# A three-layer feature-interaction kernel: layer 0 on 128 partitions, another order of the operand loads, a second place for one slice

## What was changed

- Layer 0 uses all 128 partitions: fields 0 to 31 keep three partitions each (96), and the last seven fields take one chunk each, with their rotations on the 32 partitions behind. Loads of `x0_rep` and `x0_rot` are cut into one of 96 and one of 32 rows, so there are six in place of three. The weights are laid out to match.
- `x0_spread` gets four more chunks, so that slice b has one place for even and one for odd tiles; it is loaded two tiles ahead.
- SyncE's order in a turn becomes a, c, d, e, rotations, b, and the write of the gathered rows comes at the end of the turn, for tile t+3 in place of t+2. The write cuts its rows at 80 in place of 64.
- Two small operands of the dense network move into space that is free only at the end, and are loaded there.
- VectorE's loop is unrolled by two, for the two places of slice b.

```diff
-C0_ROWS = [GP] * C0
+C0_ROWS = [P] * C0
+FRONT = FIELDS - C0
+BACK = slice(GROUPS * FRONT, P)
+BACK_ROWS = P - GROUPS * FRONT
+AGAIN = -(-(FRONT + BACK_ROWS - FIELDS) * SAMPLES // SLOTS)
...
-                nc.sbuf_tensor("x0_spread", [P, C1, TILE], F32))
+                nc.sbuf_tensor("x0_spread", [P, C1 + UNIT, TILE], F32))
...
             def load_rotations(t):
-                sp.dma_start(x0_rep[:, :], x0_rows(t, 0, [[TILE, FIELDS], [0, GROUPS], [1, TILE]])
+                sp.dma_start(x0_rep[0:BACK.start, :], x0_rows(t, 0, [[TILE, FRONT], [0, GROUPS], [1, TILE]])
+                             ).then_inc(rep_loaded, 16)
+                sp.dma_start(x0_rep[BACK, :], x0_rows(t, FRONT * TILE, [[TILE, BACK_ROWS], [1, TILE]])
                              ).then_inc(rep_loaded, 16)
                 for unit in ("0a", "0b"):
                     _, c, end = UNITS[unit]
-                    sp.dma_start(x0_rot[:, c:end, :],
-                                 x0_rows(t, c * TILE, [[TILE, FIELDS], [C0 * TILE, GROUPS], [1, (end - c) * TILE]])
+                    n = (end - c) * TILE
+                    sp.dma_start(x0_rot[0:BACK.start, c:end, :],
+                                 x0_rows(t, c * TILE, [[TILE, FRONT], [C0 * TILE, GROUPS], [1, n]])
                                  ).then_inc(rot_loaded[unit], 16)
+                    sp.dma_start(x0_rot[BACK, c:end, :], x0_rows(t, (FRONT + c) * TILE, [[0, BACK_ROWS], [1, n]])
+                                 ).then_inc(rot_loaded[unit], 16)
...
-            def reload(t, half):
-                write_x0(t + 2, half)
-                for letter in SPREAD:
-                    reload_spread(t, letter)
-                reload_rotations(t + 2, half)
+            def reload(t, half, write=True):
+                for letter in "acde":
+                    reload_spread(t, letter, half)
+                reload_rotations(t + 2, half, t)
+                reload_spread(t, "b", half)
+                if write:
+                    write_x0(t + 3, 1 - half)
```

More of the change, by code:

```diff
@@ L23 @@
 GROUPS = P // FIELDS
-GP = GROUPS * FIELDS
 SLOTS = -(-FIELDS * SAMPLES // P)
@@ L30 @@
 C0 = -(-ROTATIONS // GROUPS)
-C0_ROWS = [GP] * C0
+C0_ROWS = [P] * C0
[3 more added lines that the diff above has]
+AGAIN = -(-(FRONT + BACK_ROWS - FIELDS) * SAMPLES // SLOTS)
+assert BACK_ROWS >= C0 - 1 + ROTATIONS and C0 * GROUPS >= ROTATIONS
 C1 = -(-FIELDS // 2)
@@ L49 @@
 SPREAD = {"b": (0, 4), "a": (12, 16), "c": (8, 12), "d": (4, 8), "e": (16, C1)}
+EVEN_B = C1
 SLICE = {"1a": "b", "1b": "a", "1c": "c", "1d": "d", "1e": "e",
@@ L132, in tower @@
         gathered = sb("gathered", [P, 2, SLOTS * DIM])
-        x0_rep = sb("x0_rep", [GP, TILE])
+        x0_rep = sb("x0_rep", [P, TILE])
         prod = sb("prod", [P, RING, UNIT, TILE])
@@ L141, in tower @@
         direct2 = sb("direct2", [P, TILE])
-        w0_sb = sb("w0_sb", [GP, C0, SIZE])
+        w0_sb = sb("w0_sb", [P, C0, SIZE])
         w1_sb = sb("w1_sb", [P, C1 - 1 - SPLIT[1], SIZE])
         w2_sb = sb("w2_sb", [P, C1 - 1 - SPLIT[2], SIZE])
-        w0_hi = sb("w0_hi", [GP, SPLIT[0], SIZE], F32R)
-        w0_lo = sb("w0_lo", [GP, SPLIT[0], SIZE], F32R)
+        w0_hi = sb("w0_hi", [P, SPLIT[0], SIZE], F32R)
+        w0_lo = sb("w0_lo", [P, SPLIT[0], SIZE], F32R)
         w1_hi = sb("w1_hi", [P, SPLIT[1], SIZE], F32R)
@@ L157, in tower @@
         z = sb("z", [P, 2, BATCH])
-        ctx_sb = sb("ctx_sb", [3 * CTX, BATCH])
         wt1_sb = sb("wt1_sb", [P, 2, H1])
-        wt1c_sb = sb("wt1c_sb", [3 * CTX, H1])
         wt2_sb = sb("wt2_sb", [P, M1, H2])
@@ L169, in staged @@
                 "p (c s) -> p c s", s=SIZE)
-        w1_staged, w2_staged, w0b_staged = staged(0, P, SPLIT[1]), staged(1, P, SPLIT[2]), staged(2, GP, C0)
+        w1_staged, w2_staged, w0b_staged = staged(0, P, SPLIT[1]), staged(1, P, SPLIT[2]), staged(2, P, C0)
         ws_staged = staged(3, P, 2)
@@ L176, in tower @@
             x0_rot = passing.enter_context(
-                nc.sbuf_tensor("x0_rot", [GP, C0, TILE], F32))
+                nc.sbuf_tensor("x0_rot", [P, C0, TILE], F32))
             x0_spread = passing.enter_context(
-                nc.sbuf_tensor("x0_spread", [P, C1, TILE], F32))
+                nc.sbuf_tensor("x0_spread", [P, C1 + UNIT, TILE], F32))
         z_hi = sb("z_hi", [P, 2, BATCH], F32R)
@@ L190, in tower @@
         h1_lo1 = sb("h1_lo1", [P, M1, BANK], F32R)
+        ctx_sb = sb("ctx_sb", [3 * CTX, BATCH])
+        wt1c_sb = sb("wt1c_sb", [3 * CTX, H1])
         h1_hi, h1_lo = (h1_hi0, h1_hi1), (h1_lo0, h1_lo1)
@@ L207, in tower @@
         stacked_ps, stacked_ps_end = ps[HALF:P, 7, :], ps[HALF:P, 0, :]
-        rep_ps = ps[0:GP, 3, :]
+        rep_ps = ps[:, 3, :]
         x1 = ps[:, 4, :]
@@ L224, in tower @@
         rep_ready = sem("rep_ready")
+        rows_in_hbm = sem("rows_in_hbm")
         rot_loaded = {unit: sem("rot_loaded_" + unit) for unit in ("0a", "0b")}
@@ L366, in write_x0 @@
                 n = SLOTS * DIM
-                sp.dma_start(x0_rows(tile, 0, [[n, HALF], [FIELDS * TILE, 2], [1, n]]),
-                             gathered[0:HALF, half, :].unsqueeze(1).to_broadcast([HALF, 2, n])).then_inc(x0_written[half], 16)
-                sp.dma_start(x0_rows(tile, HALF * n, [[n, FULL - HALF], [1, n]]), gathered[HALF:FULL, half, :]
+                sp.dma_start(x0_rows(tile, 0, [[n, AGAIN], [FIELDS * TILE, 2], [1, n]]),
+                             gathered[0:AGAIN, half, :].unsqueeze(1).to_broadcast([AGAIN, 2, n])
+                             ).then_inc(x0_written[half], 16)
+                sp.dma_start(x0_rows(tile, AGAIN * n, [[n, FULL - AGAIN], [1, n]]), gathered[AGAIN:FULL, half, :]
                              ).then_inc(x0_written[half], 16)
@@ L380, in load_rotations, with load_spread @@
                     _, c, end = UNITS[unit]
-                    sp.dma_start(x0_rot[:, c:end, :],
-                                 x0_rows(t, c * TILE, [[TILE, FIELDS], [C0 * TILE, GROUPS], [1, (end - c) * TILE]])
+                    n = (end - c) * TILE
+                    sp.dma_start(x0_rot[0:BACK.start, c:end, :],
+                                 x0_rows(t, c * TILE, [[TILE, FRONT], [C0 * TILE, GROUPS], [1, n]])
                                  ).then_inc(rot_loaded[unit], 16)
-            def load_spread(t, letter):
+                    sp.dma_start(x0_rot[BACK, c:end, :], x0_rows(t, (FRONT + c) * TILE, [[0, BACK_ROWS], [1, n]])
+                                 ).then_inc(rot_loaded[unit], 16)
+            def load_spread(t, letter, half):
                 c, end = SPREAD[letter]
+                shift = EVEN_B - c if letter == "b" and half == 0 else 0
                 if end == C1:
@@ L393, in load_spread, with reload_spread, reload_rotations @@
                 for rows, field in ((MIDDLE, c), (slice(0, P // 4), C1 + c), (slice(3 * P // 4, P), C1 + c)):
-                    sp.dma_start(x0_spread[rows, c:end, :],
+                    sp.dma_start(x0_spread[rows, c + shift:end + shift, :],
                                  x0_rows(t, field * TILE, [[0, rows.stop - rows.start], [1, (end - c) * TILE]])
                                  ).then_inc(spread_loaded[letter], 16)
-            def reload_spread(t, letter):
+            def reload_spread(t, letter, half):
+                ahead = 2 if letter == "b" else 1
                 sp.wait_ge(prod_ready, count(FORMED, t, "2" + letter))
-                load_spread(t + 1, letter)
-            def reload_rotations(tile, half):
+                load_spread(t + ahead, letter, (half + ahead) % 2)
+            def reload_rotations(tile, half, turn):
                 sp.wait_ge(x0_written[half], 8 * WRITES * (tile - half + 2))
+                sp.sem_inc(rows_in_hbm, 1)
+                sp.wait_ge(prod_ready, count(FORMED, turn, "0b"))
                 load_rotations(tile)
@@ L411, in _ @@
             for letter in SPREAD:
-                load_spread(0, letter)
+                load_spread(0, letter, 0)
             write_x0(1, 1)
-            for i in range(3):
-                sp.dma_start(ctx_sb[CTX * i:CTX * (i + 1)], ctx_t).then_inc(top_loaded, 16)
-                sp.dma_start(wt1c_sb[CTX * i:CTX * (i + 1)], wt1[2 * P:, :]).then_inc(top_loaded, 16)
             for dst, src in ((wt1_sb[:], wt1[0:2 * P, :].rearrange("(c p) n -> p c n", p=P)),
@@ L420, in _ @@
                 sp.dma_start(dst, src).then_inc(top_loaded, 16)
-            sp.wait_ge(prod_ready, count(FORMED, START, "0b"))
-            reload_rotations(1, 1)
-            def reload(t, half):
-                write_x0(t + 2, half)
-                for letter in SPREAD:
-                    reload_spread(t, letter)
-                reload_rotations(t + 2, half)
[L430 to L434, removed]
+            reload_rotations(1, 1, START)
+            sp.wait_ge(x0_written[1], 16 * WRITES)
+            load_spread(1, "b", 1)
+            write_x0(2, 0)
+            def reload(t, half, write=True):
```

(63 more changed lines are left out.)

## The computation

```python
x0 = inputs                      # [1024, 39, 16], looked up in 39 tables
xk = x0
for idx, (W, b) in enumerate(params):      # three layers of 128 outputs
    z = jnp.einsum('bhd,bkd,hks->bsd', x0, xk, W) + b[None, :, None]
    z = jax.nn.relu(z)
    if idx != n_layers - 1:
        half = z.shape[1] // 2
        xk = z[:, :half, :]                # 64 rows go to the next layer
        direct.append(z[:, half:, :])
    else:
        direct.append(z)
z = jnp.sum(jnp.concatenate(direct, axis=1), axis=-1)
h = jnp.concatenate([z, dense_ctx], axis=1)
h = jnp.maximum(h @ W_top1 + b_top1, 0.0)  # 272 -> 512
h = jnp.maximum(h @ W_top2 + b_top2, 0.0)  # 512 -> 256
y = h @ W_top3
```

## The kernel as it stood

| | us |
|---|---|
| median of 3 runs | 1296.92 |
| lowest, highest | 1295.08, 1301.0 |
| the profiled execution's own time | 1301.74 |
| its span in the profile | 1299.9 |
| TensorE matmul busy | 1229.8 (95%) |
| VectorE busy | 1074.2 (83%) |
| GpSimd busy | 974.2 (75%) |
| ScalarE busy | 625.3 (48%) |

### Profiler output for the unedited kernel

The page is one execution under the profiler, slowest core; times in us unless marked ns, Lnnn a source line. Parts: engine busy times, 40 slices in busy tenths (PEclk is TensorE's granted clock), DMA queues, the critical chain, the costliest instruction groups (busy, mean ns, idle before and its releaser), DMA issues.

```text
span 1299.9 us, 13930 instructions
## 1 busy us (share of the span) xinstructions
PE 1229.8 (95%) x3892; PEld 727.0 (56%) x3892; DVE 1074.2 (83%) x630; ACT 625.3 (48%) x610; POOL 974.2 (75%) x484
## 2 busy tenths in 40 slices
PE   2769999999999999999999999999999999999999
PEld 1436555555556555556565555555555555655655
DVE  1659889888888988898889888888888888898882
ACT  1325445445545544455554445454544544554473
POOL 6278887787888887887888777798787778874440
PEclk9879999999999999999999999999999999999999
DMA  7946787666678766666787666678666667876610
GB/s 177 225 109 189 207 225 197 184 172 185 182 215 226 208 189 190 182 191 178 222 226 200 185 176 184 174 215 225 200 188 181 172 191 204 226 212 184 184 29 1
DMA packets 70222, 240.74 MB, mean 185 GB/s; under 512 B 16891, under 2 KB 33819, under 8 KB 50086
## 3 DMA queue, kind: packets, MB, share of 16 engines
q1 hardware_dynamic: 59974, 238.01, 65.3%
q0 software_dynamic: 10240, 2.64, 2.3%
HBM read 236.71 MB, written 3.87 MB: 185 GB/s over the span
## 4 chain that ended last, share of the span: by engine, by line
DMA 32%; issue 19%; PE 18%; DVE 12%; SPq 11%; POOL 5%; ACT 1%; DVEq 0%; ACTq 0%; POOLq 0%
DMA x_rot<-x_rows 17%; DMA x_spread<-x_rows 15%; DVE prod L485 11%; SPq L394 8%; PE ps L648 7%; POOL pool_lo L279 3%; POOL gathered L293 3%; PE ps L653 2%; PE ps L655 2%; PE ps L654 2%; DVE own_lo L493 2%; SPq L381 1%; SPq L377 1%; SPq L390 1%; PE ps L638 0%
## 5 line engine op out<-in xcount | busy, mean ns | idle before, releaser
L485 DVE TENSOR_TENSOR prod<-x_spread,ps 128x2048 f32<-128x2048 f32 (+1 forms) x352 | 719.5, 2089 | 102.3 <-DMA x_spread<-x_rows 66.3
L279 POOL TENSOR_TENSOR pool_lo<-prod,pool_hi 128x2048 fp32r<-128x2048 f32 x128 | 585.9, 4577 | 202.7 <-ACT pool_hi L749 202.1
L648 PE MATMUL ps<-prod,w_sb 128*128 128x512 f32 (+1 forms) x1408 | 640.1, 599 | 28.9 <-DVE prod L485 28.5
L648 PEld LDWEIGHTS ps<-prod,w_sb 128*128 128x128 f32 (+1 forms) x1408 | 265.0, 191 | 315.9 <-issue 262.8
L749 ACT ACTIVATE pool_hi<-prod 128x2048 fp32r<-128x2048 f32 x128 | 245.1, 1915 | 374.0 <-DVE prod L485 373.8
L293 POOL DMA_INDIRECT gathered<-table,rows_sb x320 | 338.6, 1058 | 84.9 <-issue 76.8
L653 PE MATMUL ps<-pool_lo,w_hi 128*128 128x512 f32 x512 | 235.3, 460 | 11.6 <-POOL pool_lo L279 11.6
L655 PE MATMUL ps<-pool_hi,w_hi 128*128 128x512 f32 x512 | 201.4, 393 | 0.0
L654 PE MATMUL ps<-pool_hi,w_lo 128*128 128x512 f32 x512 | 200.8, 392 | 0.0
L485 DVE TENSOR_TENSOR prod<-x_rot,ps 117x1536 f32<-117x1536 f32 x64 | 128.7, 2020 | 57.6 <-DMA x_rot<-x_rows 51.8
L749 ACT ACTIVATE own_hi<-prod 117x1536 fp32r<-117x1536 f32 x64 | 108.9, 1701 | 108.5 <-DVE prod L485 108.5
(11 more groups left out here) (57 smaller groups left out, 509.9 us busy)
## 6 DMA issues: line engine op xcount, KB each, us to landing
x_spread<-x_rows SPq DMA_DIRECT2D x288, 256.0 KB, 8.7
x_spread<-x_rows SPq DMA_DIRECT2D x128, 512.0 KB, 8.0
x_rot<-x_rows SPq DMA_DIRECT2D x32, 936.0 KB
x_rot<-x_rows SPq DMA_DIRECT2D x32, 702.0 KB
x_spread<-x_rows SPq DMA_DIRECT2D x32, 384.0 KB
x_spread<-x_rows SPq DMA_DIRECT2D x64, 192.0 KB
x_rep<-x_rows SPq DMA_DIRECT2D x32, 234.0 KB
gathered<-table,rows_sb POOLq DMA_INDIRECT x320, 2.9
```

The source lines that it names most:

```text
L279: nc.gpsimd.tensor_tensor(pool_lo[:, i, 0:end - first, :], prod[:, slot(t, unit), 0:end - first, :], pool_hi[:, i, 0:end - first, :].bitca ...
L485: last = nc.vector.tensor_tensor(prod[0:rows, slot(t, unit), c - first:c - first + m, :], left(rows, c, m), right(rows, c, m), ALU.mult)
L648: mm = nc.tensor.matmul(out_ps, w_native[rows, c - native_first, :], prod[rows, slot(t, unit), c - first, :], start=begin, stop=finish)
```

## Timing with the edit

New time over old: 1.0085, so slower.

The change makes the kernel slower, by 0.85%: 1309.78 us median of 7 runs (1307.8 to 1318.36), against 1301.0 us (1295.08 to 1303.93, 7 runs) for the kernel before on the same chip. The ratio is 1.0085, with a 95% interval of 1.0052 to 1.0119.

What follows compares the result with a forecast made beforehand. TensorE was taken to set the loop's pace, with only its idle time to win. The sum was 1297 - 18 (loop) - 1 (start) = 1278 us, range 1267 to 1293.

Steps and rivals of the forecast that it cites:

- Where the time was to be won: In the loop, only TensorE's idle time, about 26 us, can be won; it comes from operands that land late.
- 128 partitions in place of 117: In layer 0, the wider layout should cost TensorE and VectorE nothing, since both go by columns.
- I expect VectorE's waits for DMA nearly to vanish: In the loop, with these waits nearly gone, two thirds to four fifths of TensorE's 26 us come back.
- which split unevenly over 16 DMA engines: Rotation loads of 117 rows split unevenly; transfers of 96 and 32 rows were to attack the waits; no separate size.
- The bytes grow by only about 2%: In the loads, the new layout adds 11 rows of 14 KB on 7.2 MB, about 2%.
- Slice b behind the rotations: In each turn, slice b, first needed by 1a, is loaded a turn ahead to attack VectorE's waits; no separate size.
- The start: Before the loop, smaller first loads gain 1 or 2 us.
- The way to the other side: Rotations behind slice e, in six issues, land 1 us later in 31 turns: about 1328 us; slower given 0.06.

## Looking back

### Why the prediction was wrong

The main cause of the slower time is that the transfers of layer 0's rotations, which set the turn, became longer. With the 128-partition layout alone, in the old order, the kernel took 1338.78 us, 2.9% more than before. The time from slice e's issue to the product of unit 0b, which waits for the rotations, grew from 15.06 to 16.83 us (mean of all turns in the loop).

**Where the time was to be won.** The prediction said that only TensorE's idle time could come back, about 26 us, and that it came from operands that land late. That was right, and the change did remove the waits it aimed at: VectorE's waits for slices fell from 15.4 to 1.7 us in 300. The time from 0b's product to e's issue became 1.6 us shorter (22.60 to 20.99). That 128 partitions in place of 117 cost TensorE and VectorE nothing was right too: from before to after VectorE's product of 0b, over 2048 columns, stayed at 2.29 us and that of 0a, over 1536, at 1.75 us, and TensorE's eight matmuls of 0b at 3.70 us. Whether the order or the second place of b gave this was not separated.

**The step that failed: "I expect VectorE's waits for DMA nearly to vanish".** It took the waits for slices and for rotations as two sums that add up and can both be removed. They lie one behind the other on a closed path: 0b's product, VectorE's work up to 2e, the issue of e, the transfers of e and of the rotations, the next 0b. The change left the rotations behind e, and e behind 2e. Waits for rotations therefore rose from 10.5 to 27.7 us in 300, and TensorE's idle time in the loop from 22.7 to 32.2 us of 980 in place of falling by two thirds or more.

**The rotations, "which split unevenly over 16 DMA engines".** They did, as far as the traces of before tell: 13 increments a transfer as the data landed, and 12.96 packets open on average while they were on their way, against 16 and 16.42 with the layout alone. And a wider spread does help: among cuts of the old 117 rows into six transfers, the one with 96 rows on 16 engines was 0.80 us a turn quicker up to 0b than the one that stayed on 13. But the prediction put at nothing what comes with it, the doubled number of transfers, and this is the largest term. Six transfers in place of three, with the bytes and engines unchanged, made that time 1.29 us longer and the kernel 40 us slower (1337.85 us).

**"The bytes grow by only about 2%".** Near enough for the whole (240.74 to 246.92 MB, 2.6%), but not for the path. In front of 0b, e and the rotations grow from 2,896 to 3,072 KB, by 6%. A kernel with the new layout that leaves out 224 KB of them reached 0b 1.25 us sooner, so 176 KB cost about 1.0 us (176 / 224 x 1.25). An estimate of the leg from these three prices: 15.06 + 1.29 - 0.80 + 0.98 = 16.53 us, where 16.83 was measured with the layout alone; 0.3 us stays unexplained.

**Slice b behind the rotations.** It was counted only as a gain, being loaded a turn ahead. With its issue held back until the rotations have landed, the changed kernel took 1300.97 us, 0.25% above before in place of 0.85%: loading it right behind them costs some 8 us. By the turns it is 0.34 us of the time between e's issue and 0b (17.18 against 16.84 us), and the rest of what this time grew by, 1.8 us, is the layout's (1.77 us with the layout alone).

**The sum of the two parts of a turn**: -1.6 us before e's issue and +2.1 us behind it give +0.5 us a turn, 16 us in 31 turns. The two profiled executions, which these turns are from, differ by 16.6 us; the medians differ by 9.

**The start** was to gain 1 or 2 us. It gained nothing: TensorE's busy time in the first 80 us went from 39.0 to 37.5 us, and the longest wait for rotations there from 12.4 to 13.1 us.

**The way to the other side** was named by its mechanism: rotations still behind e, in six issues instead of three, landing later. They did land later, by 2.1 us after e's issue, twice the 1 us assumed. The price given, 1328 us, was still too high, because it left out the 1.6 us that the new order wins before e's issue. The issues themselves were not the cause: in the changed kernel they took 0.44 to 0.61 us each in the turn read, not 0.92, and the last was done 10.8 us before 0b (mean of all turns). Order and second place are worth their while only beside the new layout (2.94% slower without them, 0.85% with them); on the old layout they made the kernel 1.2% slower. The old layout with the new order and slice b held back was not run; by the legs above it is the combination to try next.

### What to carry to other kernels

Before adding up waits, look for a closed path through the loop, and time its legs between two rows that recur in each turn; a wait removed from one leg is only won if the other leg stays as it is (here 1.6 us won and 2.1 us lost a turn). Where transfers set a leg, price a new layout by the bytes and by the number of transfers that stand in front of the waiting product (here 1.25 us for 224 KB, and 1.29 us for six transfers in place of three), not by the share of the total. A load moved behind an urgent one is not out of its way (slice b there cost some 8 us in all): hold it back until the urgent one has landed, and measure.

### What the runs showed of the hardware

**A third more DMA engine time, hardly a higher rate.** Over 8 us of the rotations' transfers, up to the landing of 0b's, in one turn each of before, after, the layout alone, and the new order with the second place of b alone:

```profile
637.00:645.00 8.00, 8.00 (x31) 5.59 (x30) 6.19 (x5) 3.95 (x6) 7.37 (x4) 1.00 0.78 222
```

```profile
645.00:653.00 8.00, 8.00 (x32) 5.60 (x31) 4.33 (x4) 3.32 (x4) 6.93 (x5) 1.00 1.04 227
```

```profile
659.00:667.00 8.00, 8.00 (x32) 5.60 (x31) 4.56 (x4) 3.32 (x4) 6.93 (x5) 1.00 0.87 185
```

```profile
642.00:650.00 8.00, 8.00 (x32) 5.60 (x31) 5.20 (x4) 3.32 (x4) 6.93 (x5) 1.00 0.96 236
```

The last two columns are the DMA share (above 1 where packets overlap) and GB/s. From before to after the share goes from 0.78 to 1.04, the rate from 222 to 227 GB/s: a third more engine time bought 2%, and slice b's packets are among those of after. With the layout alone nothing is queued behind the rotations, and the rate over their last 8 us is lower than before, 185 against 222 GB/s. One stretch is little, so here are the means of all turns over the 5 us that begin 7 us after e's issue:

| kernel | DMA share | GB/s |
|---|---|---|
| before | 0.84 | 255 |
| before, loads cut at 78 rows (six transfers, 13 engines) | 0.86 | 217 |
| before, loads cut at 96 rows (six transfers, 16 and 7 engines) | 1.01 | 231 |
| layout alone (six transfers, 16 engines) | 1.05 | 237 |
| after | 1.05 | 234 |
| order and second place of b alone (three transfers, b behind) | 1.02 | 262 |

Cutting three transfers into six lowered the rate by 38 GB/s at nearly the same share, and 16 engines in place of 13 gave back 14 to 20 of them. Each 8 KB packet took longer: 453 ns on average over the whole run of before (the slices' included), 512 in after. The limit of this stage is therefore not the number of engines at work, nor one fixed rate. Where it lies isn't shown.

**Behind a long wait the clock is lower and the matmuls take longer.** With the rotations in front of e, TensorE stood still while VectorE waited for e. Stretches of 3 us of that kernel, and two groups of its matmuls:

```profile
634.00:637.00 3.00, 1.41 (x7) 0.83 (x5) 0.00 (x0) 0.00 (x0) 2.61 (x2) 1.00 1.06 295
637.00:640.00 3.00, 0.00 (x0) 0.00 (x0) 1.65 (x1) 0.00 (x0) 2.32 (x3) 0.61 1.00 267
640.00:643.00 3.00, 2.31 (x3) 1.17 (x4) 2.06 (x4) 1.83 (x3) 2.39 (x3) 0.50 0.20 39
643.00:646.00 3.00, 3.00 (x8) 1.45 (x7) 3.00 (x2) 1.26 (x1) 0.95 (x2) 0.75 0.06 6
646.00:649.00 3.00, 3.00 (x13) 2.07 (x12) 2.49 (x2) 0.38 (x2) 0.00 (x0) 1.00 0.00 0
```

```profile
640.69 4.70 PE L682 MATMUL ps<-prod,w_sb 128*128 128x512 f32 x6 [5.28 <-DVE prod L512]
...
648.75 3.70 PE L682 MATMUL ps<-prod,w_sb 128*128 128x512 f32 x8
```

The third column from the right is the granted clock. It is 1.00 up to 637 us, falls to 0.50 while TensorE stands still for 5.28 us, stays there through the first matmuls behind the wait, and is back at 1.00 by 646 us. Of matmuls of one line and shape, six take 4.70 us right behind the wait and eight take 3.70 us at 1.00. The clock's records show this once a turn in this kernel, for 3.4 or 6.8 us each time. In the loop of before they show it twice, for 3.4 us each, behind waits of TensorE of 1.56 and 1.72 us, and 0b's eight matmuls took 5.40 us there in place of 3.70; with the layout alone 12 times, behind waits of 1.64 to 3.19 us. Waits of such a length were not always followed by it: after has 12 of over 1.5 us in its loop, and 7 falls of the clock. In this kernel TensorE's busy time was 1300.7 us, and with the layout alone 1244.5, for the same 3,892 recorded matmuls that took 1229.8 us before. So TensorE's time grew by 70.9 and 14.7 us with the longer waits, for the same matmuls. How much of the 15 us more with the layout alone adds to the kernel's 42 us, and how much only fills time in which TensorE would have waited anyway, isn't shown.
